# Last attention step: tile 0's projection and normalisation placed ahead of tile 1's last two heads, and units 4 to 6 copied by ScalarE

## The diff under test

In step 7 ScalarE copies units 4, 5, 6 and 7 in place of unit 7 alone. TensorE's list takes all four blocks of tile 0's projection in one piece, ahead of the transposes of units 4 and 5; the transposes of the rounded x rows are cut out of `hidden`, and those of tile 0 stand behind the first block of tile 1's projection. VectorE's list takes the sum and the normalisation of tile 0 ahead of the last sums of the softmax and the last output of attention. ScalarE's list takes the absolute value of the gains and the copy of tile 0's transposed rows ahead of the copy of tile 1's last attention block.

```diff
--- before.py
+++ after.py
@@ -1180,7 +1180,7 @@
     HALF = T // 2
     ON_DVE = (1, 4, 7)
     ON_ACT = tuple(u for u in range(U) if u not in ON_DVE)
-    LAST_ON_ACT = (7,)
+    LAST_ON_ACT = (4, 5, 6, 7)
     NW = G * QT
     SLOTS = 3
     STEP = float(2 ** 24)
@@ -1413,12 +1413,12 @@
                         act.wait_ge(vh_s, i)
                     act.activation(SQ[:, :], HR[:, :], ACT.Square, accum_out=ss[:, 0:1]).then_inc(rr_s, 1)
 
-                act.wait_ge(otp_s, 4)
-                act.copy(OT[:, 1, KB - 1, :], PTO[1][:, (KB - 1) * P:]).then_inc(ot_s, 1)
                 act.wait_ge(c["gains_in"], 48)
                 act.activation(G2, G2, ACT.Abs).then_inc(g2_s, 1)
                 act.wait_ge(wi_s, WM1_FREE)
                 x_transposed(act, act.copy, 0)
+                act.wait_ge(otp_s, 4)
+                act.copy(OT[:, 1, KB - 1, :], PTO[1][:, (KB - 1) * P:]).then_inc(ot_s, 1)
                 act.wait_ge(exp_s, NW * HG)
                 for i in range(QT):
                     hidden(i)
@@ -1552,21 +1552,18 @@
                 copy_out(w, 1)
                 output(w - 1)
                 dve.wait_ge(wi_s, WM0_FREE)
-                for t in range(QT):
-                    dve.wait_ge(otp_s, t + 1)
-                    ot_copied(t, slice(0, KB - 1))
-                    copy_out(w, 2 + t)
-                copy_out(w, 4)
+                dve.wait_ge(otp_s, 1)
+                ot_copied(0, slice(0, KB - 1))
+                copy_out(w, 2)
+                copy_out(w, 3)
                 dve.wait_ge(otp_s, 3)
                 ot_copied(0, slice(KB - 1, KB))
-                copy_out(w, 5)
+                ot_copied(1, slice(0, KB - 1))
+                dve.wait_ge(c["gains_in"], 48)
+                projected(0)
+                normalise(0)
                 inverse_sums(w)
-                copy_out(w, 6)
-                projected(0)
                 output(w)
-
-                dve.wait_ge(c["gains_in"], 48)
-                normalise(0)
                 projected(1)
                 normalise(1)
                 for t in range(1, QT):
@@ -1655,7 +1652,7 @@
                         if k == KB - 1:
                             last.then_inc(px_s, 1)
 
-                def hidden(i):
+                def x_transpose(i):
                     pe.wait_ge(xi_s, i + 1)
                     if i >= 1:
                         pe.wait_ge(xt_s, i)
@@ -1663,6 +1660,8 @@
                         last = pe.transpose(PTX[:, k * 64:(k + 1) * 64].bitcast(BF16),
                                             XI[:, i, k * P:(k + 1) * P], c["identb"][:, :])
                     last.then_inc(xp_s, 1)
+
+                def hidden(i):
                     pe.wait_ge(xt_s, i + 1)
                     for q in range(F // 512):
                         if i >= 1 and q % 2 == 0:
@@ -1716,23 +1715,26 @@
                 pe.wait_ge(ot_s, 1)
                 o_transpose(0, range(KB - 1, KB))
                 pe.wait_ge(wps_s, KB)
-                project(0, range(2))
+                project(0, first)
+                pe.wait_ge(ot_s, 2)
+                project(0, range(KB - 1, KB))
                 pair(transposes, 2)
                 pair(products, 1)
-                pe.wait_ge(ot_s, 3)
-                project(0, range(2, KB))
                 pair(transposes, 3)
                 pair(products, 2)
+                pair(products, 3)
+                pe.wait_ge(ot_s, 3)
                 project(1, range(1))
-                pair(products, 3)
+                x_transpose(0)
                 project(1, range(1, KB - 1))
                 pe.wait_ge(o_s, NW)
                 o_transpose(1, range(KB - 1, KB))
                 pe.wait_ge(ot_s, 4)
                 project(1, range(KB - 1, KB))
                 pe.wait_ge(wi_s, HG * NB)
-                for i in range(QT):
-                    hidden(i)
+                hidden(0)
+                x_transpose(1)
+                hidden(1)
                 pe.wait_ge(wi_s, 2 * HG * NB)
                 for i in range(QT):
                     hidden_transpose(i)
```

## What the kernel has to compute

```python
x = x + _L0_xattn_ref(_layernorm(x), ctx_2048)      # FP8-rounded product
x = x + _L0_ffn_ref(_layernorm(x), ...)             # two-expert adapter layer
x = x + _L1_xattn_ref(_layernorm(x), ctx_2048, ...) # the part changed:
#   out = softmax steps (0..255) @ value steps, per head of 16
#   return out @ Wp + bp
x = x + _L1_ffn_ref(_layernorm(x), w1, g1, w2, g2)
#   h = _bitlinear(x, w1, g1); h = square(relu(h)); return _bitlinear(h, w2, g2)
#   _bitlinear: rmsnorm, round the rows to 127 steps, ternary weights, product
```

## The kernel as it stood

| | |
|---|---|
| time, median of 3 (lowest, highest) | 377.22 us (377.02, 379.01) |
| profiled execution | 378.6 us, span of its slowest core (5) 376.8 us |
| spans of cores 0 to 7 | 373.2, 368.3, 367.4, 371.6, 371.2, 376.8, 373.5, 371.0 us |
| mean granted TensorE clock, cores 0 to 7 | 0.958, 0.963, 0.963, 0.967, 0.945, 0.950, 0.967, 0.959 |
| busy of core 5 | TensorE 320.0, VectorE 288.6, ScalarE 219.5, GpSimd 182.8 us |
| chain that ended last, largest shares | TensorE output product 8% and 4%, projection (L1654) 6%, hidden product (L1673) 4%, hidden square (L1407) 3% |

### One profiled run, no edit

The page is one execution under the profiler, slowest core; times in us unless marked ns, Lnnn a source line. Parts: engine busy times, 40 slices in busy tenths (PEclk is TensorE's granted clock), DMA queues, the critical chain, the costliest instruction groups (busy, mean ns, idle before and its releaser), DMA issues. The chain is left out here.

```text
span 376.8 us, 6254 instructions; the slowest of 8 cores (367.4 to 376.8 us)
## 1 busy us (share of the span) xinstructions
PE 320.0 (85%) x2236; PEld 219.8 (58%) x2236; DVE 288.6 (77%) x541; ACT 219.5 (58%) x348; POOL 182.8 (49%) x242
## 2 busy tenths in 40 slices
PE   0499999799999989999999785898886788897875
PEld 0356777577777767877777342156654556563332
DVE  0879987276657579699899757999995899968582
ACT  1664536535665653545565212469997699964751
POOL 2564784344664243756556000267776677633200
PEclk9999999989999999999999969589999899999969
DMA  6999503035543372252358844149379993100001
GB/s 124 341 304 303 188 0 114 5 106 181 177 129 118 130 244 71 70 173 79 78 208 312 257 190 173 55 143 292 126 239 247 335 275 140 57 2 0 1 2 56
DMA packets 19507, 56.94 MB, mean 151 GB/s; under 512 B 2578, under 2 KB 3346, under 8 KB 18452
## 3 DMA queue, kind: packets, MB, share of 16 engines
q1 hardware_dynamic: 19184, 56.01, 47.0%
q10 hardware_dynamic: 292, 0.53, 0.6%
HBM read 55.88 MB, written 0.66 MB: 150 GB/s over the span
## 5 line engine op out<-in xcount | busy, mean ns | idle before, releaser
L1444 DVE CUSTOM_DVE_ANT_0 d_scores<-d_ps,key_scales_bcast 128x1024 f32<-128x1024 f32 x64 | 75.8, 1218 | 7.3 <-DMA key_scales_bcast<-s_sk_late 4.4
L345 POOL TENSOR_TENSOR f_ffn_low<-f_ffn,f_w_high 128x512 fp32r<-128x512 f32 x32 | 48.7, 1521 | 66.2 <-ACT f_w_high L515 66.2
L1381 ACT ACTIVATE d_steps<-d_scores,d_bias,query_scales 128x2048 uint16<-128x2048 f32 x32 | 67.2, 2100 | 5.1 <-POOL d_bias L1334 5.1
L1596 PE MATMUL d_ps<-key_stepsT,query_stepsT 128*128 128x512 bf16 x128 | 43.2, 426 | 11.8 <-DVE d_max L1444 9.1
L1616 PE MATMUL d_pp<-identb,d_steps 128*128 128x128 bf16 x512 | 36.5, 224 | 6.3 <-DVE d_stepsT L1468 6.3
L1616 PEld LDWEIGHTS d_pp<-identb,d_steps 128*128 128x128 bf16 x512 | 30.6, 100 | 9.6 <-DVE d_stepsT L1468 7.7
L345 POOL TENSOR_TENSOR f_ctx_split_v<-ctxT,f_ctx_split_v 128x512 fp32r<-128x512 f32 x16 | 22.5, 1406 | 19.6 <-ACT f_ctx_split_v L515 19.5
L1333 POOL TENSOR_SCALAR d_minus_largest<-d_max,d_minus_sq 128x1 f32<-128x1 f32 x32 | 11.9, 373 | 40.5 <-DVE d_max L1444 39.5
L1626 PEld LDWEIGHTS d_po<-value_steps,d_stepsT 128*128 128x128 f16 x512 | 20.7, 97 | 15.1 <-DVE d_stepsT L1468 3.4
L1374 ACT COPY d_stepsT<-d_pp 128x512 uint32<-128x512 uint32 x36 | 20.3, 585 | 15.2 <-PE d_pp L1616 15.2
L655 ACT ACTIVATE f_gelu<-f_ph,f_bias 128x256 f32<-128x256 f32 x16 | 7.6, 474 | 33.9 <-PE f_ph L1027 33.9
(11 more groups left out here) (283 smaller groups left out, 816.9 us busy)
## 6 DMA issues: line engine op xcount, KB each, us to landing
key_scales_bcast<-s_sk_early SPq DMA_DIRECT2D x16, 768.0 KB, 7.4
f_ffn<-in_ffn SPq DMA_DIRECT2D x16, 640.0 KB, 5.4
values_and_weights<-in_w1T SPq DMA_DIRECT2D x8, 512.0 KB, 6.4
values_and_weights<-in_w2T SPq DMA_DIRECT2D x8, 512.0 KB, 6.9
weight_blocks<-in_w2T SPq DMA_DIRECT2D x4, 1024.0 KB, 12.2
key_scales_bcast<-s_sk_late SPq DMA_DIRECT2D x16, 256.0 KB, 8.1
ctxT<-in_ctxT SPq DMA_DIRECT2D x3, 1024.0 KB, 13.7
ctxT<-in_w1T SPq DMA_DIRECT2D x2, 1024.0 KB, 6.5
```

Source lines behind the costliest of these rows:

```text
L345: return eng.tensor_tensor(out.bitcast(F32R), x, y, ALU.subtract)
L1381: act.activation(PI[:, j, :], S[:, j, :], ACT.Exp, bias=nb[:, w, j:j + 1], scale=c["sq"][:, w % QT, HG * (w // QT) + j:HG * (w // QT) + j ...
L1444: dve.tensor_tensor_reduce(S[:, j, h * HALF:(h + 1) * HALF], PS[:, u % 2, :], SK[:, SLOT_OF[head % RING], h * HALF:(h + 1) * HALF], 1.0, - ...
L1596: last = pe.matmul(PS[:, h, q * 512:(q + 1) * 512], Q[:, w % QT, w // QT, j, :], K[:, w // QT, at:at + 512], start=True, stop=True)
```

## On the chip

New time over old: 0.9951, so close to no change.

| | before | after |
|---|---|---|
| time, median of 18 runs each | 377.43 us (375.62 to 380.59) | 376.0 us (373.26 to 377.76) |
| ratio | | 0.9951, 95% interval 0.9931 to 0.9971 |
| profiled execution, span of its slowest core | 378.6 us, 376.8 us | 374.74 us, 373.0 us |

The interval is 1.1 to 2.6 us of 377.43. From the page after (core 1, the slowest of eight, spans 364.3 to 373.0 us): totals, and TensorE's busy share and granted clock in 40 slices.

The account below looks back on a forecast made before the run. Bound by a cross-engine chain: tile 0's rounded rows, transpose and copy, hidden product, ScalarE's squares. Core 5 gains 1.2 us, or about 2 if its clock holds; 1.4 us was taken, giving 375.8 us, range 374.2 to 377.4.

Parts of the forecast that it names:

- about 2 us was said: Core 5's gain if the first half of tile 0's hidden product keeps its clock; without that 1.2 us.
- Tile 0's rows ready near 342.4, hidden product near 346.2 on core 5: Tile 0's normalisation moves forward: rows ready near 342.4 in place of just before 346.03, hidden product 1.2 us earlier.
- VectorE gives part of it back, since tile 1's sum starts no earlier: Tile 1's sum still starts near 346.3, rows ready near 351.4; VectorE copies them before its products with the gains.
- 0.6 us of the hidden product's lead are left on a core at full clock: Of the hidden product's 1.2 us lead, about 0.6 us remains after VectorE's copy and two products with the gains.
- the 0.5 us that the sum lost: The forecast's count on core 5: hidden product 1.2 us earlier, about 0.6 us left on a full-clock core.
- Core 5, with the low clock in the hidden product of tile 0 before, may keep its clock there: Less idle before the product's first half, 3.38 us against 1.92 on core 0, may bring core 5 about 2 us.
- New waits could drop the clock elsewhere, at 1.46 us a core, and make the kernel slower: TensorE's new waits drop full-clock cores, 1.46 us each against 0.6 gained: 378.1 us; chance of over 0.5% slower 0.10.

## Afterwards

### Why the prediction was right

Forecast were 375.8 us, 1.4 us less than before, and a range of 374.2 to 377.4; measured were 376.0 us against 377.43, ratio 0.9951 (0.9931 to 0.9971).

The main cause of the gain is a shorter chain in the last layer. With tile 0's projection in one piece, and its sum and normalisation beside the last two heads, its rounded rows were ready 3.8 us earlier (10.78 us behind the first transpose of attention_out, before 14.59). The hidden product started 1.42 us earlier, right behind tile 1's projection, and on the best core everything from the hidden steps on came 1.1 us earlier, to the last output (39.07 in place of 40.16 us). The mean of the eight cores of a profiled execution ended 1.47 us earlier; the 0.4 us above the chain's 1.1 go with another distribution of TensorE's low clock.

That the number came within 0.2 us is partly luck. The chain gave 0.5 us more than forecast. Core 5, the slowest before and the one that the number was worked out for, ended 3.8 us earlier behind the first transpose (39.08 in place of 42.84) where about 2 us was said. Against both stands the low clock on other cores, in a product that the forecast did not name: the last of the eight ends was at 40.95 us, on a core with the low clock in the last output product.

Point by point:

- *Tile 0's rows ready near 342.4, hidden product near 346.2 on core 5.* These are 10.9 and 14.7 us behind the first transpose of attention_out; measured were 10.78 and 14.43. TensorE did wait for the rows, 0.88 us where 1 was said.
- *VectorE gives part of it back, since tile 1's sum starts no earlier.* Shown: that sum started at 14.63 us (before 14.50), and VectorE's normalisation of tile 1 and its products with the gains replaced ScalarE's squares on the chain of waits.
- *0.6 us of the hidden product's lead are left on a core at full clock.* The mechanism was right and the size too small: the hidden steps of tile 0 started 1.10 us earlier (24.70 in place of 25.80). Of the 0.5 us that the sum lost, 0.3 is in tile 1's rows, ready at 19.61 us where the sum had 19.9. The sum doesn't list what lies behind them, so the other 0.2 can't be placed; one part is the two products with the gains, which took 2.36 us together and not 1.23 each.
- *Core 5, with the low clock in the hidden product of tile 0 before, may keep its clock there.* All eight cores did (3.40 to 3.63 us; before, three of eight took 4.6 to 5.3). What the prediction didn't see is the output product of tile 0: low clock on all eight cores before (5.0 to 6.4 us), on none after, as TensorE's wait ahead of it fell from 2.5 to 2.85 us to at most 1.4.
- *New waits could drop the clock elsewhere, at 1.46 us a core, and make the kernel slower.* The low clock did move: into the hidden product of tile 1 on five cores, where it cost 0.2 to 0.4 us, and into the output product of tile 1 on three, where it cost 1.5 to 1.7. It wasn't enough to turn the sign. The new wait is of 1.62 us, ahead of the transposes of tile 1's rounded rows: the hidden product of tile 0 ends earlier and those rows do not come earlier. With this wait (the changed kernel, and that with the copies left on VectorE) nine of 16 cores had the low clock in the hidden product of tile 1; with at most 0.5 us in its place none of 32 had it. No run changes this wait alone.

Neither part of the change does it alone. The kernel before with only the three copies given to ScalarE took 378.02 us against 378.08 (ratio 1.0007, 0.9977 to 1.0036), and its best core ended 0.31 us earlier, for VectorE still had the last attention output ahead of the normalisation. The new orders with the three copies left on VectorE, between the sum and the normalisation of tile 0, took 380.33 us (1.0089, 1.0056 to 1.0122): the copies took 1.88 us there, TensorE then waited 2.59 us for the rows, and a core at full clock ended 1.65 us behind the changed kernel. Other places for these copies in VectorE's list were not tried. The one detail that the gain doesn't need is the early transpose of tile 0's rows: with it put back behind tile 1's projection the ratio to the kernel before was 0.9950 (0.9913 to 0.9986), and the best core ended 0.53 us earlier than with the whole change.

That the gain is the clock of tile 0's output product alone is ruled out by filling TensorE's wait ahead of it, in the kernel before, with products that nobody reads: it kept its full clock on all eight cores, and the time didn't fall (1.0024, 0.9988 to 1.0059; a gain of over 0.5 us is excluded). How the measured gain, 1.1 to 2.6 us, divides between the chain and the clock is known no better than from one profiled execution of each kernel: 1.1 us of chain, shown on the best cores, and about 0.4 us of clock, not isolated.

### What to carry to other kernels

Moving work to an idle engine pays only where the list of the engine that it leaves also gets a new order: read what stands ahead of the critical step in its own list, not its busy share. When a stage is pulled forward, look for the next chain that starts at a time you haven't moved (here the second tile's sum); it sets what is left. Count such a gain on a core at full clock and the clock apart, since several cores decide together and each can have the low clock in another place.

### What the runs showed of the hardware

- What TensorE did ahead of the output product of tile 0 went with its clock in it. Behind a wait of 2.5 to 2.85 us the granted clock was 0.5 in a part of the product on 15 of 16 cores (the kernel before, and that with ScalarE's copies alone); behind 2.2 us on six of eight (tile 0's rows transposed late); behind 1.4 us or less, or a wait filled with products, on none of 24 (the changed kernel, that with VectorE's copies, and that with fillers). Only the fillers isolate the wait; the other kernels differ in more. The length of one wait doesn't settle it: ahead of tile 1's hidden product 1.62 us of wait went with the low clock on nine of 16 cores.
- Here a product that kept its clock ended earlier, and TensorE then waited ahead of the next. Where the output product of tile 0 ran at full clock, TensorE waited 1.38 to 1.71 us for tile 1's hidden steps, and 11 of 27 cores had the low clock in the output product of tile 1. Where it had run at the low clock, this wait was gone, and none of 21 had it (all 48 cores of the six kernels). Whether the wait or the earlier fall decides was not isolated.
- Where the low clock stands mattered more here than how long it lasts. On average over the cores, it took 6.4 of the 36 us from 6 us behind the first transpose of attention_out on in the kernel before, 3.6 us in the changed one and 1.7 us with fillers (from windows of 1 us each), and the fillers still brought no time. It cost 0.2 to 0.4 us in the hidden product of tile 1, which has slack behind it, and 1.5 to 1.7 us in the last output product, which has none.
